# Gated retention with one exponents matmul per bank, an early state update, and gate columns behind the queries

## What was changed

`exponents` now makes each bank with one 512-column matmul: F as weights against `picks`, which holds the selection of heads and, in its partitions 32 to 34, the three parts of the running sums of all heads; `ld` has 16.0 at three entries for the matching weights rows. Those partitions are filled for each batch by three DMAs from F (`place_rows`, on SyncE's queue), for which TensorE waits at the head of a batch. The gates' 16 columns go behind the query columns in one projection (`project_qz`), keys are projected apart (`project_k`), and ScalarE copies both key tiles before `softplus`. The state update moves from the end of a batch to its beginning, into PSUM columns of the running sums, and `cross` to behind exponents(2); `split_sums` moves ahead of `add_out` and attend(3), and GpSimd's `decayed` ahead of causal(3). The rest of the diff renames, reorders the heads' columns on the host, and adapts the first batch.

```diff
--- before.py
+++ after.py
...
-        c_bc, c_bcT, c_z = ps_c[:, 0:2 * H], ps_c[:, 64:64 + T], ps_c[:, 384:384 + NT * H]
+        c_bc, c_bcT = ps_c[:, 0:2 * H], ps_c[:, 64:64 + T]
+        z = qz[:, :, D:D + H]
+
+        def qk(t, w):
+            return k[:, t] if w else qz[:, t, 0:D]
...
         @block.sync
...
+            def place_rows(b):
+
+                sp.wait_ge(f_ready, b + 1)
+                for i, s in enumerate((0, 2, 3)):
+                    sp.dma_start(picks[32 + i:33 + i].rearrange("o h c i -> o h (c i)"),
+                                 F[32 * s:32 * s + H].rearrange("h c i -> h (c i)")).then_inc(rows_in, 16)
+
             prefetch(sp)
...
+            sp.wait_ge(w_loaded, LOADED)
+            place_rows(0)
+            with sp.Fori(1, B) as b:
+                place_rows(b)
...
                 causal(b, 2)
                 if nxt:
                     qkv_scale(b + 1)
-                causal(b, 3)
-                if nxt:
                     pool.wait_ge(st_done, b + 1)
                     decayed(b + 1)
+                causal(b, 3)
...
-            def gates(b):
-                for t in range(NT):
-                    for k in range(KD):
-                        last = nc.tensor.matmul(c_z[:, t * H:(t + 1) * H], xT[:, k, t * P:(t + 1) * P], wgt[:, k],
-                                                start=k == 0, stop=k == KD - 1)
-                last.then_inc(z_done, 1)
+            def project_qz(b, t):
+
+                for i in range(KD):
+                    last = nc.tensor.matmul(ps_f[t][:, 0:D + H], xT[:, i, t * P:(t + 1) * P], wqzk[:, i, 0:D + H], start=i == 0, stop=i == KD - 1)
+                last.then_inc(qk_done, 1)
+
+            def project_k(b, t):
+                pe.wait_ge(qk_raw, b * 4 + t + 1)
+                for i in range(KD):
+                    last = nc.tensor.matmul(ps_f[t][:, 0:D], xT[:, i, t * P:(t + 1) * P], wqzk[:, i, D + H:2 * D + H], start=i == 0, stop=i == KD - 1)
+                last.then_inc(qk_done, 1)
 
...
                 for bank in range(2):
                     pl = r * HT + bank * 4
-                    nc.tensor.matmul(ps_e[:, bank], F[:, c], nsel[:, pl:pl + 4], start=True, stop=False)
-                    for i in range(4):
-                        last = nc.tensor.matmul(ps_e[:, bank, i * P:(i + 1) * P], sel[:, pl + i], F[:, c], start=False, stop=i == 3)
+                    last = nc.tensor.matmul(ps_e[:, bank], F[:, c], picks[:, pl:pl + 4, c], start=True, stop=True)
                 last.then_inc(e_done, 1)
...
             def state_update(b):
                 for hf in range(2):
-                    last = nc.tensor.matmul(ps_f[0][:, hf * P:(hf + 1) * P], kd[:, hf * P:(hf + 1) * P],
+                    last = nc.tensor.matmul(c_bcT[:, hf * P:(hf + 1) * P], kd[:, hf * P:(hf + 1) * P],
                                             v[:, 0, hf * 4:(hf + 1) * 4, 0:3:2], start=True, stop=True)
                 last.then_inc(st_done, 1)
...
             def body(b, prev, nxt, nxt2):
                 nb = b + 1
                 pe.wait_ge(f_ready, b + 1)
+                pe.wait_ge(rows_in, b * 48 + 48)
                 exponents(b, 0)
+                pe.wait_ge(qkT_ready, b * 2 + 1)
+                products(b, 0)
+                pe.wait_ge(kqd_ready, b + 1)
+                pe.wait_ge(v_ready, b + 1)
+                pe.wait_ge(dec_ready, b + 1)
+                state_update(b)
                 pe.wait_ge(qkT_ready, b * 2 + 2)
-                products(b, 0)
                 if nxt:
                     transpose_x(nb)
+                pe.wait_ge(qdT_ready, b + 1)
                 if prev:
-                    pe.wait_ge(qdT_ready, b + 1)
                     transpose_o(b - 1)
                 pe.wait_ge(exp_ready, b * U + 1)
                 exponents(b, 1)
                 if nxt:
                     pe.wait_ge(xT_ready, nb + 1)
-                    project(nb, 0, wqk, 0, qk_done)
-                    pe.wait_ge(dec_ready, b + 1)
-                    gates(nb)
+                    project_qz(nb, 0)
                 pe.wait_ge(att_raw, b * U + 1)
                 products(b, 1)
-                pe.wait_ge(qdT_ready, b + 1)
                 if prev:
                     pe.wait_ge(o_ready, b)
                 if nxt:
-                    project(nb, 1, wqk, 1, qk_done)
-                pe.wait_ge(v_ready, b + 1)
+                    project_qz(nb, 1)
                 if prev:
                     pe.wait_ge(oT_ready, b)
                 values(b, 0)
+                if nxt:
+                    project_k(nb, 0)
                 pe.wait_ge(exp_ready, b * U + 2)
                 exponents(b, 2)
                 if nxt:
-                    pe.wait_ge(qk_raw, b * 2 + 3)
+                    project_k(nb, 1)
+                cross(b)
+                if nxt:
+                    pe.wait_ge(qk_raw, nb * 4 + 3)
                     project(nb, 0, wvg, 0, vg_done)
                 pe.wait_ge(att_raw, b * U + 2)
                 products(b, 2)
                 if nxt:
-                    pe.wait_ge(qk_raw, b * 2 + 4)
+                    pe.wait_ge(qk_raw, nb * 4 + 4)
...
                 products(b, 3)
                 values(b, 2)
-                pe.wait_ge(kqd_ready, b + 1)
-                if prev:
-                    pe.wait_ge(res_ready, b)
-                elif nxt:
-                    pe.wait_ge(vg_raw, b * 2 + 3)
-                state_update(b)
                 if nxt:
                     pe.wait_ge(vg_raw, b * 2 + 4)
                     transpose_qk(nb, 0, 1)
-                cross(b)
+                    if prev:
+                        pe.wait_ge(res_ready, b)
+                    transpose_qk(nb, 1, 0)
                 values(b, 3)
                 if nxt:
-                    transpose_qk(nb, 1, 0)
                     pe.wait_ge(qkT_ready, b * 2 + 3)
                     transpose_qd(nb)
 
...
                     act.wait_ge(kqd_ready, b + 1)
-                    copy_qk(nb, 0)
-                    squares_qk(nb, 0)
-                    copy_qk(nb, 1)
+                    copy_qz(nb, 0)
+                    squares(nb, 0, 0)
+                    copy_qz(nb, 1)
+                    copy_k(nb, 0)
+                    copy_k(nb, 1)
                     softplus(nb)
                 act.wait_ge(att_raw, b * U + 1)
                 exponential(b, 2)
                 if nxt:
-                    squares_qk(nb, 1)
+                    squares(nb, 0, 1)
+                    squares(nb, 1, 0)
+                    squares(nb, 1, 1)
                     act.wait_ge(sg_ready, b + 1)
...
-                dve.wait_ge(z_done, b + 1)
-                nc.vector.tensor_scalar(zm[:].rearrange("p t h -> p (t h)"), c_z, 0.0, None, ALU.min).then_inc(z_step, 1)
+                dve.wait_ge(qk_raw, b * 4 + 2)
+                nc.vector.tensor_scalar(zm[:], z, 0.0, None, ALU.min).then_inc(z_step, 1)
                 dve.wait_ge(z_step, b + 1)
-                nc.vector.scalar_tensor_tensor(za[:].rearrange("p t h -> p (t h)"), c_z, 0.0, zm[:].rearrange("p t h -> p (t h)"),
-                                               ALU.max, ALU.subtract).then_inc(z_ready, 1)
+                nc.vector.scalar_tensor_tensor(za[:], z, 0.0, zm[:], ALU.max, ALU.subtract).then_inc(z_ready, 1)
...
             def copy_state(b):
                 dve.wait_ge(st_done, b + 1)
-                nc.vector.tensor_tensor(state[:], ps_f[0][:, 0:2 * P].rearrange("p (f n) -> p f n", f=2),
+                nc.vector.tensor_tensor(state[:], c_bcT.rearrange("p (f n) -> p f n", f=2),
                                         block_mask[:].unsqueeze(1).to_broadcast([P, 2, P]), ALU.mult).then_inc(state_ready, 1)
...
                 attend(b, 0)
+                copy_state(b)
                 if prev:
                     out_sums(b - 1)
...
                 if nxt:
                     scale_qk(nb)
                 dve.wait_ge(av_done, b * U + 2)
+                if nxt:
+                    dve.wait_ge(e_done, b * U + 4)
+                    split_sums(nb)
                 if prev:
                     add_out(b - 1)
                 attend(b, 3)
-                copy_state(b)
                 if nxt:
-                    dve.wait_ge(e_done, b * U + 4)
-                    split_sums(nb)
                     dve.wait_ge(av_done, b * U + 4)
                     scale_v(nb)
...
+    of_head = (row % 32 == np.arange(RET_H)) & (row // 32 != 1)
+    arrays["picks"] = np.repeat(-of_head[:, :, None].astype(ml_dtypes.bfloat16), NT * P, 2).reshape(P, RET_H, NT, P)
...
```

More of the change, by code:

```diff
@@ L904, in retention_positions @@
     return order
-RET_LOADS = 10
+RET_LOADS = 8
 def retention_weights(nc, ctx):
-    shapes = {"wqk": [P, KD, 2 * D], "wvg": [P, KD, 2 * D], "wgt": [P, KD, RET_H], "wo": [P, KD, D], "upto": [P, P],
-              "after": [P, P], "head_mask": [P, 2], "block_mask": [P, P], "sel": [P, RET_H, P], "nsel": [P, RET_H, P]}
```

(95 more changed lines are left out.)

## What the kernel has to compute

```python
q = rmsnorm(x @ Wq); k = rmsnorm(x @ Wk); v = rmsnorm(x @ Wv); g = x @ Wg
gt = jax.nn.log_sigmoid(x @ Wgt) / 16.0            # 16 heads of width 16
# per head, S_0 = 0:  S_t = exp(gt_t) * S_{t-1} + k_t^T v_t ;  o_t = (q_t / 4) @ S_t
bc = jnp.cumsum(g_, axis=-1)                       # g_ is gt by head and chunk
decay = jnp.exp(bc[..., :, None] - bc[..., None, :])
A = jnp.einsum('bhnid,bhnjd->bhnij', q, k) * jnp.where(mask, decay, 0.0)
o_intra = jnp.einsum('bhnij,bhnjd->bhnid', A, v)
# plus o_cross from the state, then
o = jax.nn.silu(g) * rmsnorm(o)
return o @ Wo
```

## Where the time went without the edit

| what | before |
|---|---|
| time, median of 3 (lowest to highest) | 2359.78 us (2357.41 to 2360.0) |
| the profiled execution | 2356.22 us, span 2354.5 us |
| PE / DVE / ACT / POOL busy over the span | 93 / 61 / 47 / 39 % |
| mean granted TensorE clock, whole span | 0.967 |
| retention's stretch, 985 to 1830 us | PE busy 815.14, DVE 462.01, ACT 553.67, POOL 522.81 of 845.00 us; clock 0.99 |
| one batch of it, 1500.37 to 1526.73 us (from values(0) to the next batch's) | 26.36 us; PE busy 25.64, DVE 14.60, ACT 17.61, POOL 16.84 us |
| the state update's matmuls in that batch | 0.71 us |

### One profiled run, no edit

One profiled execution on the slowest core, in us unless ns is written; L12 is line 12 of the kernel. 1 busy time (PEld: TensorE's weight loads), 2 busy tenths in 40 slices (PEclk: granted clock), 3 DMA queues, 4 the chain that ended last, 5 costly groups with the idle time before them and its releaser, 6 DMA issues. The chain is left out here.

```text
span 2354.5 us, 61724 instructions
## 1 busy us (share of the span) xinstructions
PE 2183.7 (93%) x24232; PEld 1572.2 (67%) x24232; DVE 1432.3 (61%) x3269; ACT 1111.8 (47%) x2349; POOL 925.9 (39%) x1315
## 2 busy tenths in 40 slices
PE   8899999999999979799999999999998699669996
PEld 6678888888888855556666666666665577446664
DVE  3388888888888847455555555555555478742221
ACT  2334343434343322376666666666665378512221
POOL 2211111111111100156666666666665377623332
PEclk9999999999999989899999999999999799869998
DMA  7400000000000012200000000000000022413330
GB/s 239 131 2 0 0 0 0 0 0 0 0 0 0 1 28 76 63 1 0 0 0 0 0 0 0 0 0 0 0 0 1 1 87 91 143 51 105 105 107 21
DMA packets 48286, 73.79 MB, mean 31 GB/s; under 512 B 5985, under 2 KB 36790, under 8 KB 48232
## 3 DMA queue, kind: packets, MB, share of 16 engines
q1 hardware_dynamic: 45160, 64.99, 8.5%
q0 software_dynamic: 3072, 8.07, 1.1%
HBM read 52.40 MB, written 20.97 MB: 31 GB/s over the span
## 5 line engine op out<-in xcount | busy, mean ns | idle before, releaser
L1514 DVE TENSOR_TENSOR D_att<-D_ps_s,D_dexp 128x1024 f32<-128x1024 f32 x128 | 156.8, 1225 | 191.9 <-PE D_ps_s L1183 153.5
L1084 POOL TENSOR_SCALAR_AFFINE_SELECT D_att<-D_att 128x1024 f32<-128x1024 f32 x128 | 140.2, 1095 | 263.9 <-DVE D_att L1514 263.9
L425 PE MATMUL B_ps_m<-B_wo,B_oT 128*128 128x256 f32 x1024 | 234.5, 382 | 1.2 <-ACT B_oT L543 1.2
L383 PE MATMUL B_ps_m<-B_xT,B_wq 128*128 128x256 f32 x1024 | 229.2, 382 | 0.8 <-ACT B_xT L530 0.8
L383 PEld LDWEIGHTS B_ps_m<-B_xT,B_wq 128*128 128x128 f32 x1024 | 192.2, 190 | 39.5 <-ACT B_kT_group L519 13.1
L425 PEld LDWEIGHTS B_ps_m<-B_wo,B_oT 128*128 128x128 f32 x1024 | 189.6, 190 | 28.4 <-ACT B_oT L543 1.7
L1092 POOL TENSOR_TENSOR D_orms<-D_oms,D_half 128x32 f32<-128x32 f32 x32 | 174.0, 5437 | 2.7
L600 DVE TENSOR_REDUCE B_mx<-B_ps_s 128x8 f32<-128x616 f32 x128 | 101.7, 794 | 105.6 <-PE B_ps_s L403 105.5
L525 ACT ACTIVATE B_qT<-B_ps_m 128x512 f32<-128x512 f32 x128 | 76.4, 597 | 166.2 <-PE B_ps_m L383 166.2
L1183 PE MATMUL D_ps_s<-D_q2T,D_kT 32*128 32x256 f32 x1024 | 146.7, 402 | 0.0
L1332 ACT ACTIVATE D_dexp<-D_ps_e 128x1024 f32<-128x1024 f32 x128 | 131.7, 1029 | 14.9 <-PE D_ps_e L1175 14.6
(11 more groups left out here) (316 smaller groups left out, 4765.5 us busy)
## 6 DMA issues: line engine op xcount, KB each, us to landing
A_xT<-in_xT SPq DMA_DIRECT2D x16, 512.0 KB, 4.5
res<-in_x SPq DMA_DIRECT2D x16, 512.0 KB, 4.1
x_d<-res SPq DMA_DIRECT2D x8, 1024.0 KB, 4.5
wi<-in_L_ffn_wi SPq DMA_DIRECT2D x8, 1024.0 KB, 5.0
wo<-in_L_ffn_wo SPq DMA_DIRECT2D x8, 1024.0 KB, 7.5
out<-E_fin SPq DMA_DIRECT2D x7, 1024.0 KB, 7.1
C_wgu<-in_L_ffn_gate_up SPq DMA_DIRECT2D x8, 512.0 KB, 3.6
C_wdn<-in_L_ffn_down_proj SPq DMA_DIRECT2D x8, 256.0 KB, 2.8
```

The lines of the kernel that those rows point to most:

```text
L383: last = nc.tensor.matmul(ps_m[:, bank, i * T:(i + 1) * T], wq[:, k, m * P:(m + 1) * P], xT[:, k], start=k == 0, stop=k == KD - 1)
L425: last = nc.tensor.matmul(ps_m[:, bank, 0:D], oT[:, q, r, t * P:(t + 1) * P], wo[:, r * Q + q], start=q + r == 0, stop=q + r == Q)
L1084: nc.gpsimd.affine_select(out=att[:, n % 2], in_=att[:, n % 2], compare_op=ALU.is_ge, fill=0.0, base=0, pattern=[[0, HT], [1, P]], channel ...
L1514: nc.vector.tensor_tensor(att[:, n % 2].rearrange("p h i -> p (h i)"), ps_s[:].rearrange("p a n -> p (a n)"), dexp[:, n % 2], ALU.mult).th ...
```

## Expected

The chain through four engines, not TensorE's work alone, was taken to set the batch; its gains and losses summed to about 0.45 us a batch longer, times 32, 14 us: 2373 us, 8 times in 10 between 2346 and 2396.

## Timing with the edit

Change in run time: +4.4%.

The changed kernel took 2464.23 us (median of 4, 2457.3 to 2465.56) beside 2358.6 us (median of 4) for the kernel before: ratio 1.0444, 95% interval 1.0421 to 1.0468, 4.4% slower. The forecast was 2373 us, with 2396 us as its upper end. The ratio of every later run is to the kernel before as timed beside it (2354.76 us, and 2355.03 us for the last run).

The account below looks back on a forecast made before the run.

Parts of the forecast that it names:

- the chain: Second query and key projection through four engines to values(3), then TensorE's work to the next projection; as long as a batch.
- TensorE's saving: Four exponents steps, 0.88 to 0.44 us each (1.8 us), and most of the gates' 0.96 us: 2.6 us a batch.
- The stretch from values(3) to the next projection: Two shorter exponents steps (0.9 us), a transpose leaving, the state update entering, a wait gone: 1.2 to 1.3 us gained.
- The second key copy ahead of softplus: Values(0) and exponents(2) replace the gates' 0.96 us ahead of this copy: 0.1 to 0.2 us lost.
- Split_sums ahead of attend(3): Split_sums adds 1.97 us there, less the 0.27 us attend(3) waited for its products: 1.7 us lost.
- The row copies: They have the time of add_out, attend(3), causal(3) and values(3) to land, about 4 us.
- The sum: Gains and losses together: a batch about 0.45 us longer, times 32, 14 us.
- slower: The changed kernel takes longer than the one before: chance 0.59, against 0.12 for same and 0.29 for faster.

Follow-up runs that it names:

- the last run: The kernel before with split_sums moved ahead of add_out and three unread VectorE additions behind split_sums: 2485.85 us, ratio 1.0555.

## Looking back

### Why the prediction was wrong

The main cause of the 4.4% is TensorE's clock: behind the waits that the change makes, TensorE runs at half clock, 1.2 instead of 2.4 GHz, in two batches of three. With unread matmuls in those waits, and the chain and the row copies as the change has them, the clock stayed at 1.00 and the changed kernel took 2368.22 us, 0.62% over before, in place of 4.44%. So some 90 of the 105 us are the clock. About 15 us are left, and the longer chain through the engines makes most of them, 0.34 us a batch times 32, or 11 us.

- **TensorE's saving, forecast 2.6 us a batch.** Near: with split_sums put ahead of scale_qk (VectorE's scaling of queries and keys), which shortens the chain, TensorE was busy 23.21 us a batch at full clock, before 25.64 us, so 2.4 us.
- **The stretch from values(3) to the next projection, forecast 1.2 to 1.3 us shorter.** More at full clock: 5.86 us before, 4.29 us after, 1.57 us. But in two batches of three it ran at half clock and took 8.07 us.
- **The second key copy ahead of softplus, forecast 0.1 to 0.2 us lost.** From the projection's start to the end of exponential(2) it was 10.34 us before (1494.72 to 1505.06 us) and 10.69 us in the kernel with split_sums ahead of scale_qk (1498.98 to 1509.67 us), at the same clock: 0.35 us.
- **Split_sums ahead of attend(3), forecast 1.7 us lost.** Near: attend(3) came 3.72 us behind the start of scale_qk (1521.91 to 1525.63 us), before 2.15 us (to 1512.68 us, from the line below): 1.57 us.

```profile
1510.53 1.14 DVE L1476 TENSOR_SCALAR D_qk<-D_qk,D_rms 128x256 f32<-128x256 f32 x4 [3.56 <-POOL D_rms L1070]
```

- **The row copies, forecast to land in time.** Right: issued from 1525.02 us on, landing in a median of 1.8 us each, ahead of the exponents at 1529.65 us. TensorE waits for them only ahead of the first batch, 2.8 us once.
- **The sum, 0.45 us a batch and 14 us in all.** The forecast's own terms add to 0.5 to 0.7 us, not to 0.45. Measured at full clock, the chain grew by 0.35 + 1.57 - 1.57 = 0.35 us, and by 26.70 - 26.36 = 0.34 us in the kernel with its waits filled. So 2373 us comes near the time of that kernel (2368 us), not of the changed one, and partly by luck: three terms were off by 0.1 to 0.3 us each, partly against each other, and the slip in the addition went the way of the rest.

The step that failed is the one that multiplied this sum by 32 as if the clock stayed. It took all durations from a stage with clock 1.00 and TensorE busy 25.64 of 26.36 us. But the prediction's own two sums, 2.6 us less work in a batch 0.45 us longer, say that TensorE would idle 0.72 + 2.6 + 0.45 = 3.8 us a batch where it had idled 0.72. It idled 3.28 us, of which 1.11 and 1.74 us stand close together ahead of values(3). The measured mean is 29.58 us a batch: of the 3.22 us over before, 0.34 us are the chain and 2.88 us the clock, times 32 together 103 us. Nothing in the prediction priced the second, and its range left no room for it. It leaned to "slower", and rightly, but for the chain, the small part.

The Trainium skill, "TensorE: Matmul & The Clock Gate", Part 1, says that the gate sets the clock by how busy the engine has been recently, with half and full rate as its two states; the trace agrees, with a granted clock of 0.50 over 8.07 us behind the lull and 1.00 where it held.

What the change needed was small: with split_sums put ahead of scale_qk, where VectorE waits 3.55 us anyway, the same kernel took 2316.31 us, 1.7% less than before the change.

### What to carry to other kernels

Work taken off an engine that is nearly always busy shortens a batch only as far as the chain through the other engines gives way. Subtract the new work from the new period, and when TensorE's idle time grows by microseconds a batch, price the work behind its longest waits at half clock too. A vector step that must move earlier belongs in a wait that its engine already has, not ahead of the step on which TensorE waits next. When the busy time of TensorE rises while its instructions get fewer, look at the granted clock by batch before looking for anything else.

### What was not expected of the hardware

The clock's fall came in a pattern: waits of 1.11 and 1.74 us, 0.65 us of transposes between them, were followed by half clock in two batches and by full clock in the third, over and over (30.05, 31.11, 27.59 us). So 0.34 us of chain became 3.22 us of time, and matmuls that nothing reads gave 90 us back. With the old kernel's work, a single wait of 2.92 us a batch, made by unread additions on VectorE, brought a mean clock of 0.89 in each settled batch. The clock stayed at 1.00 with 1.6 us idle in several waits of at most 1.0 us (the old kernel with split_sums alone moved), and with 1.55 us in two waits, the longer of 1.12 us (the changed kernel with split_sums ahead of scale_qk). Whether the length of the waits counts, or a batch's idle time in all, is not shown: the two kernels that lost the clock idled 3.28 and 3.29 us a batch and also had the longest waits. Why the third batch keeps the clock behind the same waits is open as well.
